# A recurrent layer with product-key experts on eight cores: one quarter of chunk 2's one-hot rows stands in step 2 instead of step 7

### What does this kernel compute?

```python
def step(S, inp):                       # recurrence, 16 heads, state 16x16 each
    r_, w_, k_, v_, kk_, b_ = inp
    sab = jnp.einsum('bhvk,bhk->bhv', S, kk_)
    S = S * jnp.exp(w_)[:, :, None, :] + sab[..., None] * b_[:, :, None, :] + v_[..., None] * k_[:, :, None, :]
    y = jnp.einsum('bhvk,bhk->bhv', S, r_)
    return (S, y)
...
v1, i1 = jax.lax.top_k(s1, TOPK)        # experts: 8 heads, 64 x 64 product keys, top 10
v2, i2 = jax.lax.top_k(s2, TOPK)
...
scores = jax.nn.softmax(vals, axis=-1)
h = jnp.einsum('bsd,bshkd->bshk', x, w_down)
h = jax.nn.gelu(h, approximate=False) * scores
out = jnp.einsum('bshk,bshkd->bsd', h, w_up)
...
x = x + s * g                           # s: recurrent branch, g: silu of the expert branch
```

### Which lines change?

One number of the table `HIGH_AT` leaves and another comes. The table holds the step of each of the 16 quarters of a tile, negative steps being those of the turn before; its entries 8 to 11 are the quarters of chunk 2. They stood in steps 2, 3, 4 and 7 and stand in steps 2, 2, 3 and 4.

```diff
 HIGH_ON_ACT = (0, 1, 2, 6)
-HIGH_AT = (-3, -2, -2, -1, -1, 0, 0, 1, 2, 3, 4, 7, 18, 19, 19, 20)
+HIGH_AT = (-3, -2, -2, -1, -1, 0, 0, 1, 2, 2, 3, 4, 18, 19, 19, 20)
```

### Where does the old version spend its time?

The page is one execution under the profiler, slowest core; times in us unless marked ns, Lnnn a source line. Parts: engine busy times, 40 slices in busy tenths (PEclk is TensorE's granted clock), DMA queues, the critical chain, the costliest instruction groups (busy, mean ns, idle before and its releaser), DMA issues.

```text
span 1296.1 us, 23941 instructions; the slowest of 8 cores (1290.5 to 1296.1 us)
## 1 busy us (share of the span) xinstructions
PE 1077.4 (83%) x8102; PEld 895.8 (69%) x8102; DVE 1104.3 (85%) x3562; ACT 582.5 (45%) x1512; POOL 877.4 (68%) x1160
## 2 busy tenths in 40 slices
PE   3468899978989889978988799978988798888973
PEld 2446677866778677866877677867777676776852
DVE  3887989989998899989998999989998998576438
ACT  1365335663366345463366255453466345622012
POOL 0036768667886779767877788677866788777500
PEclk9566979988999989998999999998999999986987
DMA  9210001010110102010101101010101010010440
GB/s 307 89 31 15 29 9 44 24 39 19 31 36 7 50 4 53 15 39 20 44 24 26 34 7 48 14 39 19 40 24 31 28 23 32 9 42 7 135 134 32
DMA packets 80987, 53.61 MB, mean 41 GB/s; under 512 B 51808, under 2 KB 77536, under 8 KB 80224
## 3 DMA queue, kind: packets, MB, share of 16 engines
q1 hardware_dynamic: 80864, 52.08, 14.0%
HBM read 41.77 MB, written 10.29 MB: 40 GB/s over the span
## 4 chain that ended last, share of the span: by engine, by line
DVE 41%; PE 30%; issue 9%; ACT 9%; POOL 8%; DMA 3%; DVEq 0%; SPq 0%; POOLq 0%
PE ps_a L1647 8%; PE ps_f L1647 8%; PE ps_h L1647 7%; PE ps_u L1647 6%; DVE ring L1624 5%; DVE t_kk L1607 4%; DVE ps_u L1613 4%; POOL t_dvk L756 2%; POOL zr L731 2%; DVE scores L1254 2%; DMA x_ff<-in_x 2%; DVE gh L1350 2%; DVE scores L1259 1%; POOL t_dvk L762 1%; DVE oh L1336 1%
## 5 line engine op out<-in xcount | busy, mean ns | idle before, releaser
L756 POOL TENSOR_TENSOR t_dvk<-ring,decay 128x384 f32<-128x384 f32 x256 | 231.4, 904 | 219.9 <-DVE ring L1624 219.7
L1647 PE MATMUL ps_u<-t_kk,cst 128*128 128x384 f32 x512 | 242.2, 557 | 93.3 <-DVE t_kk L1607 92.8
L1647 PEld LDWEIGHTS ps_f<-zr,cst 128*128 128x128 f32 x2048 | 268.5, 209 | 21.8 <-issue 8.0
L1647 PE MATMUL ps_f<-zr,cst 128*128 128x96 f32 x2048 | 271.1, 293 | 1.2 <-DVE zr L1381 1.2
L1613 DVE TENSOR_TENSOR ps_u<-ps_u,behind 128x384 f32<-128x384 f32 x256 | 142.0, 555 | 108.4 <-PE ps_u L1647 107.4
L731 POOL TENSOR_TENSOR zr<-ring,r_t 128x256 f32<-128x256 f32 x252 | 200.3, 810 | 0.0
L762 POOL TENSOR_TENSOR t_dvk<-t_dvk,vk 128x128 f32<-128x128 f32 x256 | 160.6, 627 | 24.8 <-POOL t_dvk L756 0.9
L1647 PEld LDWEIGHTS ps_u<-t_kk,cst 128*128 128x128 f32 x512 | 84.3, 203 | 124.6 <-DVE t_kk L1607 120.0
L1647 PE MATMUL ps_h<-xh,wdown 128*128 128x128 f32 x1024 | 142.3, 298 | 33.7 <-ACT gh L1002 33.5
L1647 PEld LDWEIGHTS ps_h<-xh,wdown 128*128 128x128 f32 x1024 | 135.1, 211 | 49.5 <-ACT gh L1002 44.6
L863 ACT ACTIVATE oh_a<-iota_e,neg_hi 80x128 f16<-80x128 f16 x512 | 162.1, 388 | 13.7 <-PE ps_s L1647 13.7
(11 more groups left out here) (258 smaller groups left out, 1793.1 us busy)
## 6 DMA issues: line engine op xcount, KB each, us to landing
vk<-v_scratch SPq DMA_DIRECT2D x128, 128.0 KB
x_in<-in_x SPq DMA_DIRECT2D x16, 256.0 KB, 2.8
wdown<-in_down SPq DMA_DIRECT2D x1, 4096.0 KB, 25.3
wup<-in_up SPq DMA_DIRECT2D x1, 4096.0 KB, 37.5
wdown<-kept SPq DMA_DIRECT2D x3, 960.0 KB, 9.7
cst<-in_params SPq DMA_DIRECT2D x1, 2651.5 KB, 10.6
kept_v<-xxx SPq DMA_DIRECT2D x16, 128.0 KB, 1.9
kept<-yr SPq DMA_DIRECT2D x30, 64.0 KB, 2.0
```

Source lines behind the costliest of these rows:

```text
L756: gp.tensor_tensor(v(t_dvk, 0, *STATE), state_after(j - 1), of_step(decay[turn.par], j), ALU.mult).then_inc(s_pd, 1)
L1647: return te.matmul(o, lhs, rhs, start=first, stop=last)
```

### How long did it take before?

| | before |
|---|---|
| time, median of 3 runs | 1295.41 us (1295.24 to 1298.46) |
| time of the profiled execution | 1297.87 us |
| its span on the slowest core (7) | 1296.1 us (other cores from 1290.5) |
| granted TensorE clock, cores | 0.897 to 0.904 |
| busy: TensorE, VectorE | 1077.4 us (83%), 1104.3 us (85%) |
| busy: ScalarE, GpSimd | 582.5 us (45%), 877.4 us (68%) |
| the chain that ended last | VectorE 41%, TensorE 30%, issue 9%, ScalarE 9%, GpSimd 8%, DMA 3% |

### What was expected?

ScalarE was taken to limit each tile's first turn around steps 7 to 9. Saving 8 x 1.84 = 14.7 us from 1295.4 gave 1280.7 us; a clock gain in few tiles made it 1279 us, range 1267 to 1287.

### Faster or slower?

Faster: a run takes 1.8% less time than it did.

| | before | after |
|---|---|---|
| time, median of 6 runs each | 1297.09 us | 1272.35 us |
| ratio to before | | 0.982 (95%: 0.9804 to 0.9836) |
| profiled execution | 1297.87 us | 1272.07 us |
| spans of the cores in it | 1290.5 to 1296.1 us | 1266.6 to 1270.2 us |
| granted TensorE clock, cores | 0.897 to 0.904 | 0.909 to 0.916 |

The kernel became 24.7 us faster.

What follows compares the result with a forecast made beforehand.

Steps and rivals of the forecast that it cites:

- The quarter of step 7: Chunk 2's fourth quarter on ScalarE, ahead of the Gelu TensorE awaits, was claimed to put 1.84 us on the end-setting path.
- The prediction's bound for a tile: Per tile, delay and clock gains together were capped by VectorE's 3.45 us wait for ps_u; 27.4 us over eight tiles.
- The second quarter of step 2: The quarter added in step 2 falls into ScalarE's 7.64 us idle time before the first Gelu, so it costs nothing.
- Eight tiles: TensorE's Gelu wait was read as once per tile, 4.2 us each, so removing 1.84 us eight times wins 14.7 us.
- The saved clock: Sixteen expert products behind TensorE's wait might avoid a lower clock, winning up to 1.58 us more per tile, in few tiles.
- The way to the other side: Step 8's gain waited for again at VectorE or GpSimd, step 2's added quarter delaying step 3's Gelu: 1299 us; slower 0.02.

### Why the prediction came near, and where it was wrong

The main cause of the 24.7 us: with the fourth quarter of chunk 2's one-hot rows out of step 7, ScalarE reaches the Gelu of step 8 1.82 us earlier, TensorE rests 2.88 instead of 4.70 us before the expert products of step 9, and in six tiles its clock stays at 2.4 GHz behind that rest, so that sixteen products (instructions of the trace) take 2.05 instead of about 3.6 us. That makes 1.82 + 1.55 = 3.37 us a tile, and a tile took 140.00 instead of 143.37 us; six tiles are 20.2 of the 24.7 us. Moving that one quarter to step 13 and leaving the others where they stood gave the same tiles (139.99 us); putting nearly a quarter's length of useless work (1.69 us) back into step 7 brought back 143.34 us. The split into two parts rests on one more run: where useless products kept TensorE busy through the wait and nothing else of an even turn's clock changed, the turn took 74.10 instead of 75.73 us, 1.63 us for the clock alone. The change took 3.10 us off the even turn, which leaves 1.5 us for the earlier Gelu there; the odd turn gave the other 0.26 us.

Point by point:

- *The quarter of step 7, 1.84 us, lies on the path that sets the end.* Right. The wait shrank by 1.82 us and the gain went through: VectorE, which had waited 3.45 us for ps_u, waited for nothing there, and the chain that ended last no longer passes through ScalarE in these steps. The prediction's bound for a tile, VectorE's 3.45 us of waiting, held too: it was nearly reached in six tiles.
- *The second quarter of step 2 costs nothing, in 7.64 us of idle time.* Right; 5.83 us of idle time were left.
- *Eight tiles, each with a wait far above 1.84 us: 8 x 1.84 = 14.7 us.* The count was wrong. The eight waits of TensorE for a Gelu, 33.5 us together, were seven of 4.7 us and one of 0.70 us in step 12 of the last tile. In the first tile there was no such wait: ScalarE was itself waiting for TensorE's third projection round, and its two turns won 0.5 us. In the last tile only 1.0 us came through. The term is worth 6 x 1.82 + 1.0 = 11.9 us. An average over waits was read as if all were alike; their starts tell them apart.
- *The saved clock, up to 1.58 us a tile, in few tiles.* The size was right (3.6 to 2.05 us), the count too low: six of the seven tiles with the wait kept the clock, 6 x 1.55 = 9.3 us. In the last tile the products took 3.78 us after the change too. Taken over the tiles this term was mis-sized most: 1.7 us in the forecast, 9.3 us measured.
- *Nothing was said of the last turn.* It became 3.8 us shorter, at 57.8 instead of 61.7 us, by less low clock. It was short as well (56.1 us) in the run that put 1.69 us of work back into step 7, so it is no part of the mechanism above; what shortens it stays open.
- The sum: 11.9 + 9.3 + 3.8 = 25.0 us, against 16.4 us in the forecast. The count of the waits was 2.8 us too high, the clock's part 7.6 us too low, and the last turn's 3.8 us were not foreseen. The time, 1272.35 us, lay in the range but 6.7 us below the number forecast; that these errors partly cancelled is luck.
- *The way to the other side* was put at VectorE, GpSimd and the Gelu of step 3. None of it appeared. The real danger was another one: what the clock does in the turn behind. With 0.53 us of useless ScalarE work in step 7 of the changed kernel it took 1300.8 us, with 1.07 us 1312.6 us, with 1.69 us 1293.1 us (1.0011, 1.0119 and 0.9961 of the time before). The even turns, which hold that work, grew in order (72.63, 73.61, 74.58, 75.58 us). The odd turns, which hold none, went 67.38, 69.61, 70.37, 67.76 us, and their time at 1.2 GHz 10.5, 16.4, 18.0, 10.2 us. The run with 0.53 us leaves TensorE's wait 1.3 us shorter than before instead of 1.82 us, and it was no faster than the kernel before. That 1.84 us were enough is luck: the prediction had no term by which 1.3 us would have won nothing.

The starts of the turns show what these times have in common. In the kernel before, the changed one, the one with the quarter in step 13 and the one with 1.69 us of added work, the low clock returned at the same places in nearly all tiles: the first low stretch of an odd turn was 6.8 us long in all 48 odd turns (six on each of eight cores), and tiles took 143.1 to 143.8 us or 139.9 to 140.2 us on every core, but for eight tiles of 141.4 or 138.3 us. In the other four kernels that stretch was from 3.4 to 23.9 us long and tiles took 139 to 149.5 us.

Keeping TensorE busy with useless products through the wait of the kernel before tests the clock's part alone. The expert products behind took 2.05 us again and the even turns fell by 2.7 us (1.63 us where no other low stretch went with it), but the odd turns grew by the same 2.7 us and the time stayed at 1296.6 us. The same products in the changed kernel, where there was little left to win, cost 22 us, on the slowest core nearly all in the odd turns, and the cores of one execution lay between 1268.8 and 1294.8 us. So the clock's part of the gain is shown in the even turns, but it is not a fixed price: it is kept only while the odd turns keep their short low stretch.

The Trainium skill, "TensorE: Matmul & The Clock Gate", in "Part 1: The HAM clock gate", has it that the clock's judgement runs free of the program, so that the same work can fall into either level. The trace agrees as far as cores with the same instructions, 1268.8 and 1294.8 us, can show it. What stays open is what in the first third of an odd turn decides between 3.4 and 23.9 us at the low clock. It changed with the timing of the even turn, and TensorE was busy nearly throughout whether the stretch was short (6.00 of 6.80 us) or long (6.16 of 6.80 us, then 13.53 of 13.60 us); no run shifted the odd turn alone.

### What carries over to other kernels?

Side work that ScalarE can do at any time belongs where ScalarE waits, not between a product round and the activation that TensorE's next products need; look for the instruction that stands between two chained ones in the timeline, and take its start-to-start time as the direct gain. Count the places by their starts, not by the total of a row of waits. Where TensorE's clock falls behind such a rest, a second gain can come with the first (here it was of similar size), but a kernel with a repeating tile can hand it back in a stretch that was not touched: compare turn by turn, with the granted clock beside each, and give the range for the clock's part in both directions.

### What did the runs show of the hardware that was not expected?

- In the changed kernel a rest of 2.88 us ahead of the expert products left TensorE at 2.4 GHz in six tiles of seven (2.05 us for sixteen products in 47 of 48 cases on eight cores, 2.47 us in one). In the last tile the same rest was followed by 3.78 us on every core, so the rest alone does not decide. Rests of 3.4 us were followed by 2.05 to 3.79 us for the same products, rests of 3.9 us by 2.46 to 3.79 us, rests of 4.7 us by 3.46 to 3.79 us.
- TensorE stayed at 1.2 GHz for 13.6 us in which it was busy for 13.53 us, behind 6.8 us in which it was busy for 6.16 us: in this stretch a busy engine did not get its clock back.
- The time was not monotonic in the work of one engine: 0, 0.53, 1.07 and 1.69 us of added ScalarE work in each tile gave 1272.4, 1300.8, 1312.6 and 1293.1 us (0.982, 1.0011, 1.0119 and 0.9961 of the time before).
- A table load of ScalarE took 1.28 us, and the activation behind it started 0.01 us later (690.33 + 1.28, then 691.62 us in the changed kernel).
